# Routing all tokens ahead of the latents and values, and 120 of 128 projection steps among the expert tiles

## What was changed

The first block now routes all eight chunks before the rest: per chunk the first normalisation, its transposes, the logits and the choice of experts, with the second normalisation of two chunks woven in. Counting, slots and the experts' names are computed in this block, and the scatter runs here too; under it run the second normalisation of the six other chunks and the latents and values of all chunks but parts of the first. Values of all chunks are stored from this block. The rows in DRAM are cleared in 16 transfers instead of 8. The second block starts with 8 projection steps instead of 32; the other 120 steps are interleaved with the 80 tiles, two tiles in three steps. All rotations' products with the sine are GpSimd's (before, the first 32 were VectorE's). The rotary tables and the down weights are loaded at the start of the second block.

```diff
             sp.dma_start(qk_first[:, :, :], w_qk[0]).then_inc(ahead_in, 16)
-            for n in range(chunks):
-                keep(n)
+            for n in range(CHUNKS):
+                sp.wait_ge(norm1, CT * (n + 1))
+                experts = slice(E // CHUNKS * n, E // CHUNKS * (n + 1))
+                sp.dma_start(gu_sb[:, experts, :, :], w_gu[:, experts, :, :]).then_inc(ahead_in, 16)
+            sp.wait_ge(cleared, 16 * 2 * CHUNKS)
+            sp.dma_start(past[:, :, :].rearrange("p t e -> p (t e)"), iota_tiles).then_inc(tiles_in, 16)
+            for n in range(CHUNKS):
+                for half in range(2):
+                    sp.wait_ge(v_out, VN * n + CT * (half + 1))
+                    sp.dma_start(v_scratch[n][:, H // 2 * half:H // 2 * (half + 1), :, :], v_half[half][:, :, :, :]).then_inc(kept_v[half], 16)
...
         @block.vector
+            statistics1(0)
+            for n in range(CHUNKS):
+                if n + 1 < CHUNKS:
+                    statistics1(n + 1)
+                if n == 0:
+                    dve.wait_ge(ident_in, 48)
+                normalise1(n)
+                if n == 1:
+                    dve.wait_ge(weights_in, 16 * 6)
+                if n > 0:
                     pick(n - 1)
+                if n == 2:
+                    statistics2(0)
+                if n == 3:
+                    normalise2(0)
+                if n == 4:
+                    statistics2(1)
+                if n == 5:
+                    scale_and_shift(0)
+                if n == 6:
+                    normalise2(1)
+            scale_and_shift(1)
+            pick(CHUNKS - 1)
...
+            end = give_slots()
+            statistics2(2)
+            statistics2(3)
+            name_experts(end)
+            normalise2(2)
+            for n in range(2, CHUNKS):
+                if n == 2:
+                    statistics2(4)
+                if n + 1 < CHUNKS:
+                    normalise2(n + 1)
+                scale_and_shift(n)
+                if n == 2:
+                    for k in range(5, CHUNKS):
+                        statistics2(k)
+            weigh()
...
         @block.scalar
+            for n in range(CHUNKS):
+                clear(2 * n)
+                clear(2 * n + 1)
+                turn_out(n)
+            latents(0, 0)
...
+            latents(0, 1)
+            values(0)
+            for n in range(1, CHUNKS):
+                latents(n, 0)
+                latents(n, 1)
+                values(n)
...
         @block.gpsimd
+            pool.wait_ge(slots_set, 1)
+            pool.wait_ge(cleared, 16 * 2 * CHUNKS)
+            pool.wait_ge(norm1, CT * CHUNKS)
+            for k in range(CHOICES * TILES):
+                if k in SCATTERS_BEFORE:
+                    power2(*BATCHES[SCATTERS_BEFORE.index(k)])
+                t, choice = divmod(k, CHOICES)
+                nc.gpsimd.indirect_dma_start(slot_rows, bass.IndirectOffsetOnAxis(ap=slots[:, choice, t:t + 1], axis=0),
+                                             xn_all[:, t, :], None).then_inc(scattered, 16)
...
         @block.tensor
+            for n in range(CHUNKS):
+                turn1(n)
+                if n == 1:
+                    pe.wait_ge(weights_in, 16 * 6)
+                if n > 0:
+                    router_logits(n - 1)
+                if n == 5:
+                    turn2(0)
+                if n == 7:
+                    turn2(1)
+            router_logits(CHUNKS - 1)
+            latents(0, 0)
+            count_choices()
+            pe.wait_ge(routed_out, CHUNKS)
+            latents(0, 1)
+            values(0)
+            latents(1, 0)
+            latents(1, 1)
+            values(1)
+            turn2(2)
+            for n in range(2, CHUNKS):
+                latents(n, 0)
+                latents(n, 1)
+                if n + 1 < CHUNKS:
+                    turn2(n + 1)
+                values(n)
...
 def phase_experts(...)
-    FIRST = 32
-    TURN = (STEPS - FIRST) * 5 // SLOT_TILES
+    FIRST = 8
+    assert 2 * (STEPS - FIRST) == 3 * SLOT_TILES
...
-            k, r = divmod(s - FIRST, TURN)
-            return 5 * k + r if r < 5 else None
+            k, r = divmod(s - FIRST, 3)
+            return (2 * k, None, 2 * k + 1)[r]
...
-                if s == HALF_AT:
-                    load_down(0)
-                if s == FIRST - 1:
-                    sp.wait_ge(scattered[0], 16 * CHOICES * TILES // HALVES)
-                    sp.wait_ge(scattered[1], 16 * CHOICES * TILES // HALVES)
+                if s == 1:
                     for n in range(AHEAD):
                         load_rows(n)
+                    load_down(0)
                     load_down(1)
...
         @block.gpsimd
-            pool.wait_ge(slots_set, 1)
-            for t in range(TILES):
-                for choice in range(CHOICES):
-                    nc.gpsimd.indirect_dma_start(slot_rows, bass.IndirectOffsetOnAxis(ap=slots[:, choice, t:t + 1], axis=0),
-                                                 xn_all[:, t, :], None).then_inc(scattered[HALVES * t // TILES], 16)
             pool.wait_ge(tables_in, 32)
-            for s in range(FIRST, STEPS):
+            for s in range(STEPS):
```

More of the change, by code:

```diff
@@ L79, in sem, with phase_norm @@
         return self.ctx.enter_context(self.nc.semaphore(name))
[L82 to L86, removed]
+def phase_norm(nc, x, wdq, wdkv, wuv, router, ln_scale, ln_bias, identity, iota, earlier, iota_tiles,
+               w_qk, w_gu, v_scratch, slot_rows, cT, slots, weights, tile_expert, ident, qk_first,
+               chosen, totals, rank, upto, xn_all, moments1, rstd1, wuv_sb, gu_sb):
+    CHUNKS = TOKENS // CH
+    AHEAD_OF_ROUTE = 2
+    BATCHES = [(2, 4), (4, 8)]
+    SCATTERS_BEFORE = [4, 14]
+    VN = 2 * CT
+    PICKS = 6
+    ZEROS = 5
     with ExitStack() as ctx:
@@ L101, in phase_norm @@
         router_sb = m.sb("router_sb", [P, KD, E])
-        EMPTY = SLOT_TILES // chunks
-        zeros = m.sb("zeros", [P, EMPTY * D])
+        zeros = m.sb("zeros", [P, ZEROS * D])
+        past = zeros[0:1, :].rearrange("p (t e) -> p t e", e=E)
+        assert ZEROS * D == SLOT_TILES * E
         earlier_sb = m.sb("earlier_sb", [P, P])
@@ L115, in phase_norm @@
         both = m.sb("both", [P, TILES, E])
+        slots_f = m.sb("slots_f", [P, CHOICES, TILES])
+        tiles_i = m.sb("tiles_i", [P, E], mybir.dt.int32)
+        tiles_f = m.sb("tiles_f", [P, E])
+        ends = [m.sb(f"ends{n}", [P, E]) for n in range(2)]
+        starts = m.sb("starts", [P, E])
+        expert_f = m.sb("expert_f", [1, SLOT_TILES])
         t_bank = [m.bank(f"t_bank{n}") for n in range(4)]
@@ L118, in phase_norm @@
         v_bank = [m.bank(f"v_bank{n}") for n in range(2)]
+        ident_in = m.sem("ident_in")
         weights_in = m.sem("weights_in")
-        ident_in = m.sem("ident_in")
-        x_loaded = [m.sem(f"x_loaded{n}") for n in range(chunks)]
+        ahead_in = m.sem("ahead_in")
+        tiles_in = m.sem("tiles_in")
+        x_loaded = [m.sem(f"x_loaded{n}") for n in range(CHUNKS)]
+        consts_set = m.sem("consts_set1")
+        zeros_set = m.sem("zeros_set")
+        cleared = m.sem("cleared")
+        small1 = m.sem("small1")
+        small2 = m.sem("small2")
+        rstd1_set = m.sem("rstd1_set")
+        rstd2_set = m.sem("rstd2_set")
         norm1 = m.sem("norm1")
         norm2 = m.sem("norm2")
[L125 to L128, removed]
+        turned1 = m.sem("turned1")
+        turned2 = m.sem("turned2")
         evac_x = m.sem("evac_x")
         evac_h = m.sem("evac_h")
+        routed = m.sem("routed")
+        routed_out = m.sem("routed_out")
+        picked_set = m.sem("picked_set")
+        gap_set = m.sem("gap_set")
+        ratio_set = m.sem("ratio_set")
+        counted = m.sem("counted")
+        route = m.sem("route")
+        slots_set = m.sem("slots_set")
+        scattered = m.sem("scattered")
         latent = m.sem("latent")
@@ L134, in phase_norm, with latent_parts @@
         v_out = m.sem("v_out")
-        routed = m.sem("routed")
-        routed_out = m.sem("routed_out")
         kept_v = [m.sem(f"kept_v{u}") for u in range(2)]
[L138 to L145, removed]
         block = ctx.enter_context(nc.Block())
         x_t = x.rearrange("(m j p) d -> m p j d", p=P, j=CT)
[L149 to L155, removed]
         def tiles(n):
             return slice(CT * n, CT * (n + 1))
+        def latent_parts():
+            return ((1, wdkv_sb), (0, wdq_sb))
         @block.sync
@@ L173, in _ @@
             sp.dma_start(wuv_sb[:, :], wuv).then_inc(weights_in, 16)
-            sp.dma_start(iota_sb[:, :], iota).then_inc(weights_in, 16)
             sp.dma_start(earlier_sb[:, :], earlier).then_inc(weights_in, 16)
-            for n in range(2, chunks):
+            for n in range(3, CHUNKS):
                 load(n)
-            def keep(n):
-                sp.wait_ge(latent_out, 2 * (n + 1))
```

(186 more changed lines are left out.)

526 lines of the change are left out of this document (207 added, 319 removed).

## The computation

```python
xn = layernorm(x)
# attention branch (normalises again)
h = layernorm(xn) * ln_scale + ln_bias
c_q, c_kv = h @ w_down_q.T, h @ w_down_kv.T          # latents, width 128
q, k, v = heads(c_q @ w_up_q.T), heads(c_kv @ w_up_k.T), heads(c_kv @ w_up_v.T)   # 16 heads of 64
q, k = rope(q), rope(k)
attn = softmax(q @ k.T / 8) @ v @ w_out.T + xn
# expert branch
top_vals, top_idx = top_k(xn @ router_w, 2)
weights = softmax(top_vals)
ffn = sum over the two chosen e: weights[e] * ((silu(gate_e) * up_e) @ w_down[e])   # gate_e, up_e = xn @ w_gate_up[e]
out = x + attn + ffn
```

## The kernel as it stood

| | us |
|---|---|
| median of 3 runs | 2947.95 |
| lowest, highest | 2944.4, 2951.02 |
| profiled execution, its own time | 2946.35 |
| profiled execution, span in the trace | 2944.5 |
| PE busy | 2823.4 (96%) |
| DVE busy | 2348.9 (80%) |
| POOL busy | 2363.2 (80%) |
| ACT busy | 1468.8 (50%) |

### Its profile

One profiled execution on the slowest core, in us unless ns is written; L12 is line 12 of the kernel. 1 busy time (PEld: TensorE's weight loads), 2 busy tenths in 40 slices (PEclk: granted clock), 3 DMA queues, 4 the chain that ended last, 5 costly groups with the idle time before them and its releaser, 6 DMA issues.

```text
span 2944.5 us, 51269 instructions
## 1 busy us (share of the span) xinstructions
PE 2823.4 (96%) x17540; PEld 1574.0 (53%) x17540; DVE 2348.9 (80%) x2658; ACT 1468.8 (50%) x1844; POOL 2363.2 (80%) x1140
## 2 busy tenths in 40 slices
PE   8767899989999999999999999999999999999998
PEld 4423555545555555555555555555555555555554
DVE  6677677777888788888888888888888888888885
ACT  3266677754444444444444444444444444444443
POOL 1073333348999999999999999999999999999996
PEclk9887999979999999999999999999999999999999
DMA  8597766660202020202020202020202020211100
GB/s 282 218 324 278 222 222 215 222 189 19 56 26 62 20 64 21 65 19 63 19 65 19 64 19 65 24 66 19 65 19 64 19 64 21 62 34 50 47 12 24
DMA packets 143106, 252.18 MB, mean 86 GB/s; under 512 B 17114, under 2 KB 83546, under 8 KB 136931
## 3 DMA queue, kind: packets, MB, share of 16 engines
q1 hardware_dynamic: 135522, 221.29, 24.6%
q0 software_dynamic: 6144, 16.79, 1.8%
q10 hardware_dynamic: 1152, 10.49, 0.8%
HBM read 131.05 MB, written 117.44 MB: 84 GB/s over the span
## 4 chain that ended last, share of the span: by engine, by line
PE 77%; ACT 1%; DVE 1%; issue 1%; ACTq 0%
PE s_bank L979 30%; PE s_bank L960 25%; PE a_bank L944 8%; PE s_bank L966 8%; PE s_bank L1016 4%; PE s_bank L991 2%; DVE maxes L1077 1%; ACT probs L1052 1%; ACT acc L1058 1%; PE s_bank L1004 0%; DVE acc L1155 0%; DVE acc L1144 0%; DVE s_bank L1098 0%; DVE l_turned L1091 0%; DVE normed L1105 0%
## 5 line engine op out<-in xcount | busy, mean ns | idle before, releaser
L1211 POOL TENSOR_TENSOR sums<-sums,probs 128x1024 f32<-128x1024 f32 x699 | 1773.6, 2537 | 65.9 <-ACT probs L1052 0.2
L1077 DVE TENSOR_REDUCE maxes<-a_bank 128x2 f32<-128x1024 f32 x1024 | 1201.0, 1225 | 141.8 <-PE a_bank L944 140.4
L1052 ACT ACTIVATE probs<-s_bank 128x1024 f32<-128x1024 f32 x1024 | 1049.7, 1027 | 221.0 <-PE s_bank L966 123.4
L979 PE MATMUL s_bank<-probs,v_sb 128*64 128x512 f32 x4096 | 925.3, 594 | 0.3 <-ACT probs L1052 0.3
L979 PEld LDWEIGHTS s_bank<-probs,v_sb 128*64 128x64 f32 x4096 | 286.6, 137 | 508.5 <-issue 478.5
L1062 ACT ACTIVATE o_raw<-s_bank 128x512 f32<-128x512 f32 x64 | 38.3, 598 | 1000.2 <-PE s_bank L979 1000.2
L966 PE MATMUL s_bank<-row_max,ones_row 64*128 64x512 f32 x2048 | 404.0, 390 | 0.0
L960 PE MATMUL s_bank<-q_hl,k_first 64*128 64x512 f32 x2304 | 337.9, 398 | 1.6 <-ACT o_raw L1062 1.4
L960 PE MATMUL s_bank<-q_hl,k_second 64*128 64x512 f32 x2304 | 337.1, 397 | 2.2 <-ACT probs L1052 2.1
L759 POOL TENSOR_TENSOR by_sin<-turned,sin_sb 128x512 f32<-128x512 f32 x96 | 122.2, 1273 | 243.5 <-ACT turned L632 243.5
L960 PEld LDWEIGHTS s_bank<-q_hl,k_second 64*128 64x128 f32 x2304 | 192.7, 185 | 86.9 <-ACT probs L1052 60.1
(11 more groups left out here) (134 smaller groups left out, 2893.1 us busy)
## 6 DMA issues: line engine op xcount, KB each, us to landing
qk_scratch<-hi SPq DMA_DIRECT2D x128, 256.0 KB, 2.2
qk_scratch<-lo SPq DMA_DIRECT2D x128, 256.0 KB, 2.2
q_hl<-qk_scratch SPq DMA_DIRECT2D x192, 128.0 KB, 2.6
k_first<-qk_scratch SPq DMA_DIRECT2D x32, 512.0 KB, 8.9
v_sb<-v_scratch SPq DMA_DIRECT2D x64, 256.0 KB, 11.2
k_second<-qk_scratch SPq DMA_DIRECT2D x32, 512.0 KB, 8.3
slot_rows<-zeros ACTq DMA_DIRECT2D x8, 1280.0 KB, 9.1
v_scratch<-v_half SPq DMA_DIRECT2D x10, 1024.0 KB, 4.4
```

The lines of the kernel that those rows point to most:

```text
L979: mm = nc.tensor.matmul(own(c, 0)[DH * u:DH * (u + 1), 0, :], v_sb[w][:, u, s, :], probs[:, 2 * s + u, :], start=(s == 0), stop=(s == KT - 1))
L1052: nc.scalar.activation(probs[:, 2 * s:2 * s + 2, :], own(c, s)[:, :, :], ACT.Exp, scale=SCALE).then_inc(exp_done, 1)
L1077: nc.vector.tensor_reduce(maxes[:, :, s // 4, s % 4:s % 4 + 1], a_bank[s % 2][:, :, :], AX.X, ALU.max).then_inc(max_done, 1)
L1211: nc.gpsimd.tensor_tensor(total[:, :, :], probs[:, 0:2, :] if n == 1 else total[:, :, :], term, ALU.add).then_inc(add_done, 1)
```

## Forecast, written ahead of the run

The scatter, then TensorE, was taken to set the end of the rebuilt stretch. A tile stage starting 16 us earlier but 22 us longer gave +6 us: 2953 us predicted, range 2936 to 2970; slower 0.44, faster 0.29, same 0.27.

## Timing with the edit

The kernel now needs 0.59% more time.

The kernel after takes 2965.26 us (median of 4 runs, 2959.31 to 2967.89) against 2946.42 us for the kernel before (4 runs, one more than in the table above). The ratio is 1.0059, with a 95% interval of 1.0039 to 1.0079: 18.8 us slower.

What follows compares the result with a forecast made beforehand.

Steps and rivals of the forecast that it cites:

- a tile stage that starts 16 us earlier: Start of the tile stage: about 237 us, 16 us earlier than before, after slots some 39 us earlier and time given back.
- TensorE bounds the tile stage: Tile stage: TensorE is the engine that sets its length, so projections moved into it add their time there.
- TensorE at 99% from the first tile on: From the first rotation of a step with an expert tile (253.3 us before): TensorE 99% busy at full clock.
- The 24 projections at 21 to 24 us: Tile stage: 24 more projections, each two records of 0.5 us, at most 1.0 us, add 21 to 24 us.
- Slots at 108 us: First block: two early chunks, counting and about 15 us of slot arithmetic give slots at about 108 us, some 39 us earlier.
- Routing a chunk was taken at 9 to 10 us: First block, per chunk: statistics, a normalisation and the choice of experts take 9 to 10 us, against 13.8 in the old loop.
- First tile at 237 us: Start of the tile stage: about 237 us, after the block's end at about 205 and about 32 us of bare work.
- 90 us to the end of the scatter: From slots at about 108 us: the scatter's 84 us plus perhaps 5 us of GpSimd waiting for a power, ending at 198.
- 7 to the end of the block: Behind the scatter: from its end at 198 us to about 205, when the last values are stored and the block has ended.
- 32 for what lies bare behind it: Before the first tile: tables and down weights no longer load under the scatter and 8 projections run, about 32 us.
- the scatter set the first tile before: Kernel before, ahead of the tiles: the scatter, slots at 146.8 us and issues until 231.7, set the first tile's start at 253.3.

## Review

### Why the prediction had the direction right and the size too small

The main cause of the 18.8 us: the stage in which projections are interleaved with the experts' tiles holds 24 more projection steps, and it takes 33.4 us longer (385.2 against 351.7 us), while the first tile comes only 14.5 us earlier. Each added step costs TensorE 0.86 us of work, 20.6 us for 24, and a pause of 0.52 us (a turn of two tiles and three projections takes 9.14 us where its work is 8.62), 12.5 us for 24. Together that is 33.1 us. The forecast was a tile stage that starts 16 us earlier and is 22 us longer, 6 us in sum; the measured time was inside its range.

- **That TensorE bounds the tile stage: right.** It is busy for 80.3 of 83 us. With only the order on ScalarE and VectorE changed, so that the silu and the gating product go first in a step behind one without a tile, it was busy for all 83, the stage fell to 370.8 us and the kernel to 2948.9 us. The denser stores (235 GB/s against 220) had no part in it: the reordered kernel moved 249 GB/s. The forecast had TensorE at 99% from the first tile on, at full clock, but its row was of 414 to 497 us: in the kernel before, between 317 and 331 us, TensorE was busy for 5.7 of 14 us at a granted clock of 0.78. That stop is in both kernels (TensorE waits 8.03 us before and 9.66 after), so the difference does not come from it.
- **The 24 projections at 21 to 24 us: the step that failed.** The sum took a moved projection at its work alone. The work was sized well (20.6 us); the pause was left out. In the kernel before it stood in the trace already: six steps with five tiles took 20.77 us (412.92 to 433.69), and 5 x 3.02 + 6 x 0.86 is 20.26.

```profile
412.92 0.38 PE L590 MATMUL xt_bank<-ident,upto 128*128 128x128 f32 x2
413.57 0.44 PE L596 MATMUL gt_bank<-ident,work 128*128 128x128 f32 x2 [0.27 <-DVE work L739]
...
433.69 0.38 PE L590 MATMUL xt_bank<-ident,upto 128*128 128x128 f32 x2
434.34 0.44 PE L596 MATMUL gt_bank<-ident,work 128*128 128x128 f32 x2 [0.27 <-DVE work L739]
```

  The pause is there once for each step without a tile, 16 times before and 40 times after. The same reordering on the kernel before took 16 of them away and made it 6 us faster (0.9979 times, 0.9968 to 0.9990). The kernel before with nothing but the new interleaving had a tile stage of 384.8 us, and the kernel after with nothing but the old interleaving had one of 350.2 us (one profile each): nothing else in the change was seen to lengthen it.
- **Slots at 108 us: nearly ten too early.** They came at 117.6 us. Routing a chunk was taken at 9 to 10 us and took 10.7 in its plain form, 12.0 to 12.7 with a second normalisation or its statistics woven in; for 5.3 us of most chunks VectorE waits for the transposes and logits, as its timeline after shows:

```profile
38.77 1.38 DVE L239 TENSOR_SCALAR xn_all<-xn_all,moments,rstd 128x256 f32<-128x256 f32 x4
45.44 0.22 DVE L267 COPY logits<-c_bank 128x64 f32<-128x64 f32 x1 [5.29 <-PE c_bank L486]
```

- **First tile at 237 us: right within 2 us, by errors that cancel.** From the slots on the forecast had 90 us to the end of the scatter, 7 to the end of the block, and 32 for what lies bare behind it. The scatter took 86.8 us (117.9 to 204.7; its issues had been read as 1.27 us apart, while before they were 1.33 apart on the average, so that the 84 us taken for 64 of them were right). The values kept up with it, and the next block began 6.2 us later. Tables, eight slow steps and the down weights then lay bare for 28 us, counted from the first load of the tables:

```profile
210.89 0.34 SPq L622 DMA_DIRECT2D cos_sb<-in_cos_t  x1
```

  These three terms together made good 8 of the 10 us by which the slots were late. With a quarter of the tables the first tile came 2.9 us earlier. So of 28.9 us won at the slots 14.5 are left at the first tile.
- **That the scatter set the first tile before: wrong, and it hid where the gain came from.** The kernel before with 8 steps under the scatter instead of 32, and the new interleaving behind them, had its first tile at 233.3 us, 20 us earlier, with nothing routed earlier. It was the 32 steps, slowed to over 2 us each and stalled behind value stores (ScalarE once waited 10.95 us for one), that ended late; what made that store late is not shown. In the kernel before:

```profile
227.65 0.60 ACT L637 ACTIVATE v_late<-gu_bank 128x512 f32<-128x512 f32 x1 [10.95 <-DMA v_scratch<-v_late]
```

  The rebuilt front (what runs ahead of the tiles), with its slots 28.9 us earlier, has its first tile 5.7 us later than that. In time the two fronts differ the other way: with the new interleaving, and the silu and the gating product first, the kernel with the rebuilt front took 2948.9 us and that with the old one 2955.0. That difference lies in attention, where the old front with the new interleaving lost about 10 us: GpSimd waited 25.7 us at the turns of its loop, and near the end TensorE waited once, 9.25 us, for GpSimd's sums, which it did in no kernel with the rebuilt front. What GpSimd waits for at the turns stays open: the kernels that show these waits moved 132 or 133 packets of instructions on one DMA queue and the others 106 or 107, but nothing was run to test whether instructions are what is missing.

### What to carry to other kernels

Work moved into a stage that one engine bounds can cost more than that engine's time for it, here 1.38 us a step where the work was 0.86: look in the trace for what a step of that kind costs now, by the starts of one turn, and take that, pauses included. Where two engines hand a result back and forth in program order, a step that brings two of one kind close together can make a short, urgent operation wait behind the long ones, as the silu did here; moving it ahead in the queue gave back 14 us of the tile stage. And before a transfer is called the thing that sets a start, see whether the work that runs under it ended before it did.

### What the runs showed of the hardware that was not expected

Eight transposes of a chunk took 1.97 us while tokens were routed (at 77.08 us) and 1.04 us under the scatter (at 160.88 us), though the granted clock reads 1.00, full speed (2.4 GHz), in both stretches (76 to 79 us and 160 to 162 us):

```profile
77.08 1.97 PE L471 MATMUL t_bank<-ident,xn_all 128*128 128x128 f32 x8 [5.20 <-DVE xn_all L239]
78.85 3.44 PE L486 MATMUL c_bank<-router_sb,xnT_c 128*128 128x16 f32 x16
...
160.88 1.04 PE L471 MATMUL t_bank<-ident,xn 128*128 128x128 f32 x8
```

In the first stretch TensorE stood still for 5.20 us just before, in the second it had worked without a gap. The Trainium skill says on its page "TensorE: Matmul & The Clock Gate", in the section "Seeing it yourself", that the clock gate's events in a trn2 trace were seen to be unreliable; these rows fit that, as the time nearly doubles while the column stays, but no run here separates the clock from another cause. It matters for sizing: a chain of short TensorE work with waits between is to be costed by rows from such a chain.
